# A decoder layer in a software pipeline: orders of their own for the four compute engines in the last full pass, and separate buffers for the FFN input

## The edit

ORDER becomes four lists, one for each engine. They have the old sequence without the steps in which that engine does nothing, and serve all passes but pass 15. Pass 15 gets four lists of its own, LAST_PE, LAST_ACT, LAST_DVE and LAST_POOL. The step counts of the semaphores and the alternation of the PSUM buffers follow the list of the pass. x2_hi and x2_lo become buffers of their own, and ScalarE's wait on the FFN product is gone. In the lists, S.wo and R.wo are the two output projections with their residual and statistics, S.xn and R.xn the norms behind them, B.cs the split of the context, B.ck its keys, B.cv its values, B.x1t and C.x2t the transposes of x1 and x2, B.cq the queries, C.ff the FFN product, C.res and C.nrm its residual and norm, B.n the scores for the row maxima, B.mt their transpose, B.s the scores for the softmax, B.o the products with the values and their normalisation, B.h the split of those.

```diff
-ORDER = ("B.cs A.n0 S.wo R.wo S.xn A.n1 B.cv0 C.x2t R.xn A.v C.ff A.n2 A.n3 X.x C.res B.x1t B.ck A.n4 A.n5 C.nrm B.cq0 "
-         "A.mt B.cq1 B.n0 A.s0 A.s1 B.n1 A.s2 B.n2 B.n3 X.qk B.cv1 B.mt A.o0 B.s0 B.s1 A.s3 B.o0 B.o1 B.h0 A.s4 B.s2 "
-         "B.h1 A.s5 B.s3 B.o2 B.h2 B.o3 A.o1 B.h3").split()
+PE_ORDER = ("A.n0 S.wo R.wo A.n1 B.cv0 C.x2t A.v C.ff A.n2 A.n3 B.x1t B.ck A.n4 A.n5 B.cq0 A.mt B.cq1 B.n0 A.s0 "
+            "A.s1 B.n1 A.s2 B.n2 B.n3 X.qk B.cv1 B.mt A.o0 B.s0 B.s1 A.s3 B.o0 B.o1 A.s4 B.s2 A.s5 B.s3 B.o2 B.o3 "
+            "A.o1").split()
...
+LAST_PE = ("S.wo R.wo B.ck B.x1t B.cv0 C.x2t B.cq0 C.ff B.cq1 B.n0 B.n1 B.n2 B.n3 B.cv1 B.mt B.s0 B.s1 B.o0 B.s2 "
+           "B.o1 B.o2 B.s3 B.o3").split()
+LAST_ACT = ("B.cs B.ck B.x1t B.cv0 C.x2t B.cq0 B.cq1 C.ff B.cv1 B.mt B.s0 B.s1 B.s2 B.h0 B.h1 B.s3 B.h2 B.h3").split()
+LAST_DVE = ("S.wo R.wo R.xn B.ck B.x1t S.xn C.x2t B.cq0 C.ff B.cq1 B.n0 B.n1 B.n2 B.n3 C.res C.nrm B.o0 B.o1 B.o2 "
+            "B.o3").split()
+LAST_POOL = ("R.wo B.cs S.wo C.res B.h0 B.h1 B.h2 B.h3 R.xn").split()
...
+FILLS = [{k: [s for s in order if s[0] in v] for k, v in SLOTS_OF.items()} for order in (PE_ORDER, LAST_PE)]
...
+LAST_STEPS = cross_steps(LAST_PE, LAST_ACT, LAST_DVE, LAST_POOL)
...
-        x2_hi, x2_lo = x1_hi, x1_lo
+        x2_hi = sb("x2_hi", [P, KD, T], F32R)
+        x2_lo = sb("x2_lo", [P, KD, T], F32R)
...
-            return b * len(STEPS[name]) + STEPS[name].index(step) + 1
+            steps = LAST_STEPS.get(name, STEPS[name]) if isinstance(b, int) and b == NB - 1 else STEPS[name]
+            return b * len(steps) + steps.index(step) + 1
...
-                for step in ORDER:
+                last_iteration[0] = isinstance(i, int) and i == NB - 1
+                for step in last if last_iteration[0] else order:
...
                 elif fill == "x1t":
                     wait(act, "pe_b", b, "x1t")
-                    if again:
-                        wait(act, "pe_c", b - 1, "ff")
                     nc.scalar.copy(x1_hi[:].rearrange("p k c -> p (k c)"), S[:, 0, :]).then_inc(s, 1)
```

More of the change, by code:

```diff
@@ L44 @@
 R_ALL = R_MAX + 1
-ORDER = ("B.cs A.n0 S.wo R.wo S.xn A.n1 B.cv0 C.x2t R.xn A.v C.ff A.n2 A.n3 X.x C.res B.x1t B.ck A.n4 A.n5 C.nrm B.cq0 "
-         "A.mt B.cq1 B.n0 A.s0 A.s1 B.n1 A.s2 B.n2 B.n3 X.qk B.cv1 B.mt A.o0 B.s0 B.s1 A.s3 B.o0 B.o1 B.h0 A.s4 B.s2 "
-         "B.h1 A.s5 B.s3 B.o2 B.h2 B.o3 A.o1 B.h3").split()
+PE_ORDER = ("A.n0 S.wo R.wo A.n1 B.cv0 C.x2t A.v C.ff A.n2 A.n3 B.x1t B.ck A.n4 A.n5 B.cq0 A.mt B.cq1 B.n0 A.s0 "
+            "A.s1 B.n1 A.s2 B.n2 B.n3 X.qk B.cv1 B.mt A.o0 B.s0 B.s1 A.s3 B.o0 B.o1 A.s4 B.s2 A.s5 B.s3 B.o2 B.o3 "
+            "A.o1").split()
+ACT_ORDER = ("B.cs B.cv0 C.x2t A.v C.ff X.x B.x1t B.ck B.cq0 A.mt B.cq1 A.s0 A.s1 A.s2 X.qk B.cv1 B.mt B.s0 B.s1 "
+             "A.s3 B.h0 A.s4 B.s2 B.h1 A.s5 B.s3 B.h2 B.h3").split()
+DVE_ORDER = ("A.n0 S.wo R.wo S.xn A.n1 C.x2t R.xn C.ff A.n2 A.n3 C.res B.x1t B.ck A.n4 A.n5 C.nrm B.cq0 B.cq1 B.n0 "
+             "B.n1 B.n2 B.n3 X.qk A.o0 B.o0 B.o1 B.o2 B.o3 A.o1").split()
+POOL_ORDER = ("B.cs S.wo R.wo R.xn X.x C.res B.h0 B.h1 B.h2 B.h3").split()
+LAST_PE = ("S.wo R.wo B.ck B.x1t B.cv0 C.x2t B.cq0 C.ff B.cq1 B.n0 B.n1 B.n2 B.n3 B.cv1 B.mt B.s0 B.s1 B.o0 B.s2 "
[4 more added lines that the diff above has]
+LAST_POOL = ("R.wo B.cs S.wo C.res B.h0 B.h1 B.h2 B.h3 R.xn").split()
 OFFSET = {"X": 2, "A": 1, "R": 0, "B": 0, "S": -1, "C": -1}
-NO_FILL = ("cs", "xn", "res", "nrm", "x", "h0", "h1", "h2", "h3")
 BY_BANK = ("ck", "cq0", "cq1", "qk")
 SLOTS_OF = {"A": "AXR", "B": "BSC"}
-FILLS = {k: [s for s in ORDER if s[0] in v and s[2:] not in NO_FILL] for k, v in SLOTS_OF.items()}
+FILLS = [{k: [s for s in order if s[0] in v] for k, v in SLOTS_OF.items()} for order in (PE_ORDER, LAST_PE)]
 LAST_READER = {"X.qk": "dve_x k_lo", "A.v": "act_a v", "A.mt": "act_a mt", "R.wo": "dve_r add", "S.wo": "dve_s add",
@@ L72, with steps_of @@
 S_BLOCKS = [("old", 0), ("old", 1), ("new", 0), ("old", 2), ("old", 3), ("new", 1)]
[L75 to L80, removed]
+def steps_of(order, stage, parts):
+    return [p for s in order if s[0] == stage for p in parts.get(s[2:], "").split()]
+PE_PARTS = {**{s[2:]: s[2:] for s in PE_ORDER}, **{s: f"{s}_bank0 {s}" for s in BY_BANK}}
@@ new lines, in cross_steps @@
+def cross_steps(pe, act, dve, pool):
+    return {
+        "pe_b": steps_of(pe, "B", PE_PARTS),
+        "act_b": steps_of(act, "B", {"cs": "c_hi", "ck": "k_hi0 k_hi1", "x1t": "x_hi", "cq0": "q0_bank0 q0", "cq1": "q1_bank0 q1",
+                                "cv0": "v0", "cv1": "v1", "mt": "mt",
+                                "s0": "e0", "s1": "e1", "s2": "e2", "s3": "e3",
+                                **{f"h{n}": f"o_hi{n}" for n in range(4)}}),
+        "dve_b": steps_of(dve, "B", {"ck": "k_lo0 k_lo1", "x1t": "x_lo", "cq0": "q_lo0_bank0 q_lo0", "cq1": "q_lo1_bank0 q_lo1",
+                                **{f"n{n}": f"m{n}" for n in range(4)},
+                                **{f"o{n}": f"turn{n} rec{n} den{n} out{n}" for n in range(4)}}),
+        "pool_b": steps_of(pool, "B", {"cs": "c_lo", **{f"h{n}": f"o_lo{n}" for n in range(4)}}),
+    }
@@ L83 @@
 STEPS = {
-    **{f"pe_{stage.lower()}": steps_of(stage) for stage in OFFSET},
-    "act_x": "x_hi q_hi k_hi".split(),
+    **{f"pe_{stage.lower()}": steps_of(PE_ORDER, stage, PE_PARTS) for stage in OFFSET if stage != "B"},
+    "act_x": steps_of(ACT_ORDER, "X", {"x": "x_hi", "qk": "q_hi k_hi"}),
     "dve_x": "q_lo k_lo".split(),
     "pool_x": ["x_lo"],
-    "act_a": ["v", "mt"] + [f"e{n}" for n in range(6)],
-    "dve_a": [f"m{n}" for n in range(6)] +
-             [f"{w}{n}" for n in range(2) for w in ("turn", "rec", "den", "even", "odd", "out")],
+    "act_a": steps_of(ACT_ORDER, "A", {"v": "v", "mt": "mt", **{f"s{n}": f"e{n}" for n in range(6)}}),
@@ L91 @@
+    "dve_a": steps_of(DVE_ORDER, "A", {**{f"n{n}": f"m{n}" for n in range(6)},
+                                       **{f"o{n}": f"turn{n} rec{n} den{n} even{n} odd{n} out{n}" for n in range(2)}}),
     "dve_r": "add stat0 stat1 aggr0 aggr1 norm0 norm1".split(),
     "pool_r": "veps rstd x1b".split(),
[L93 to L100, removed]
+    **cross_steps(PE_ORDER, ACT_ORDER, DVE_ORDER, POOL_ORDER),
     "dve_s": "add stat0 stat1 aggr0 aggr1 norm0 norm1".split(),
@@ L121, in build_layer @@
         ps = {st: [ctx.enter_context(nc.psum_tensor(f"ps_{st}{i}", [P, 2, 512], F32)) for i in range(2)] for st in "AB"}
+        last_iteration = [False]
         def slot(st, fill):
-            if fill in NO_FILL:
+            if f"{st}.{fill}" not in PE_ORDER:
                 return None
             pool = "A" if st in SLOTS_OF["A"] else "B"
-            return ps[pool][FILLS[pool].index(f"{st}.{fill}") % 2]
+            return ps[pool][FILLS[last_iteration[0]][pool].index(f"{st}.{fill}") % 2]
         def pair(name, shape):
@@ L263, in nothing, with run_iterations @@
             pass
-        def run_iterations(eng, before={}, **stages):
+        def run_iterations(eng, order, last, before={}, **stages):
             def iteration(i):
-                for step in ORDER:
+                last_iteration[0] = isinstance(i, int) and i == NB - 1
+                for step in last if last_iteration[0] else order:
                     b = i + OFFSET[step[0]]
@@ L419, in slot_free @@
             def slot_free(st, fill, b):
-                fills = FILLS["A" if st in SLOTS_OF["A"] else "B"]
-                pos, i = fills.index(f"{st}.{fill}"), b - OFFSET[st]
+                pool = "A" if st in SLOTS_OF["A"] else "B"
+                i = b - OFFSET[st]
+                fills = FILLS[last_iteration[0]][pool]
+                pos = fills.index(f"{st}.{fill}")
                 for _ in range(2 * len(fills)):
@@ L426, in slot_free @@
                     if pos < 0:
-                        pos, i = pos + len(fills), i - 1
+                        i = i - 1
+                        fills = FILLS[isinstance(i, int) and i == NB - 1][pool]
+                        pos += len(fills)
                     before = i + OFFSET[fills[pos][0]]
@@ L539, in b_ @@
                 S = slot("B", fill)
-                if fill in NO_FILL:
-                    return
                 slot_free("B", fill, b)
@@ L691, in _ @@
             pe.wait_ge(w_split, 2)
-            run_iterations(pe, {-1: constants_ready, 0: ffn_weight_ready}, X=x_step, A=a, R=r_, B=b_, S=s_, C=c_)
+            run_iterations(pe, PE_ORDER, LAST_PE, {-1: constants_ready, 0: ffn_weight_ready}, X=x_step, A=a, R=r_, B=b_, S=s_, C=c_)
         @block.scalar
@@ L831, in _ @@
             split_hi(1)
-            run_iterations(act, {-1: other_weights, 0: output_weights}, X=x_step, A=a, R=nothing, B=b_, S=nothing, C=c_)
+            run_iterations(act, ACT_ORDER, LAST_ACT, {-1: other_weights, 0: output_weights}, X=x_step, A=a, R=nothing, B=b_, S=nothing, C=c_)
         @block.vector
@@ L1054, in output_weights @@
```

(4 more changed lines are left out.)

## What the kernel has to compute

```python
x = layernorm(x + attn(x, Wq, Wk, Wv, Wo))                    # 16 heads of 16, causal, ALiBi
x = layernorm(x + xattn(x, ctx_768, Wq, Wk, Wv, Wo, bo))      # 16 heads of 64, 120 context rows
x = layernorm(x + tanh(x @ weight @ aux_weight1 @ aux_weight2 + bias))
```

## Where the time went without the edit

| | |
|---|---|
| time, median of 3 runs | 916.84 us (912.99 to 921.17) |
| profiled execution, its own time | 914.1 us |
| its span | 912.3 us |
| TensorE (PE) busy | 825.4 us (90% of the span) |
| VectorE (DVE) busy | 637.5 us (70%) |
| ScalarE (ACT) busy | 359.6 us (39%) |
| GpSimd (POOL) busy | 187.1 us (21%) |
| chain that ended last | PE 55%, DVE 20%, issue 9%, ACT 7% |

### One profiled run, no edit

The page is one execution under the profiler, slowest core; times in us unless marked ns, Lnnn a source line. Parts: engine busy times, 40 slices in busy tenths (PEclk is TensorE's granted clock), DMA queues, the critical chain, the costliest instruction groups (busy, mean ns, idle before and its releaser), DMA issues.

```text
span 912.3 us, 24220 instructions
## 1 busy us (share of the span) xinstructions
PE 825.4 (90%) x9200; PEld 686.4 (75%) x9200; DVE 637.5 (70%) x1183; ACT 359.6 (39%) x586; POOL 187.1 (21%) x215
## 2 busy tenths in 40 slices
PE   3557999999999999999999999999999999999874
PEld 3346878787878878787878878787878878786753
DVE  7226677686868777686868777686868777686642
ACT  2033434445262434445262434445262434434230
POOL 2002031222213031222213031222213031212111
PEclk9567999999999999999999999999999999999976
DMA  5651220404031220404031220404031230400000
GB/s 195 168 170 55 71 79 14 138 26 130 20 113 47 77 83 12 136 24 133 14 112 47 76 83 12 136 24 133 15 111 49 72 87 12 125 24 12 12 1 12
DMA packets 66640, 65.27 MB, mean 72 GB/s; under 512 B 9272, under 2 KB 62648, under 8 KB 66256
## 3 DMA queue, kind: packets, MB, share of 16 engines
q1 hardware_dynamic: 66608, 64.82, 23.7%
HBM read 43.53 MB, written 20.97 MB: 71 GB/s over the span
## 4 chain that ended last, share of the span: by engine, by line
PE 55%; DVE 20%; issue 9%; ACT 7%; SPq 3%; DMA 3%; DVEq 1%; POOL 0%; ACTq 0%; POOLq 0%
PE ps_B L414 17%; PE ps_A L414 8%; PE ps_B L627 5%; DVE nmax L878 5%; DVE r L840 3%; PE ps_A L517 3%; PE ps_B L607 3%; ACT p_old L745 3%; PE ps_A L508 3%; DMA q_st<-shift 3%; PE ps_B L564 2%; PE ps_A L466 2%; ACT p_x L799 2%; PE ps_B L441 2%; PE ps_A L488 2%
## 5 line engine op out<-in xcount | busy, mean ns | idle before, releaser
L878 DVE TENSOR_REDUCE nmax<-ps_A 128x4 f32<-128x1024 f32 (+1 forms) x96 | 114.1, 1216 | 19.4 <-PE ps_A L466 17.0
L1096 POOL TENSOR_TENSOR cq_lo<-x,cq_hi 128x512 fp32r<-128x512 f32 x32 | 41.1, 1285 | 416.0 <-ACT cq_hi L788 416.0
L769 ACT COPY cv<-ps_B 120x512 f32<-120x512 f32 x32 | 18.8, 586 | 165.5 <-PE ps_B L564 165.5
L466 PE MATMUL ps_A<-mask_b,ident_b 64*128 64x256 bf16 (+2 forms) x768 | 78.6, 283 | 0.0
L414 PE MATMUL ps_B<-w_xo_hi,cq_hi 128*128 128x256 f32 x256 | 73.5, 287 | 3.6 <-POOL cq_lo L1096 3.6
L943 DVE TENSOR_REDUCE nmax_x<-ps_B 128x8 f32<-128x960 f32 x64 | 71.1, 1151 | 7.6 <-PE ps_B L592 7.5
L627 PE MATMUL ps_B<-p_x,cv 120*32 120x256 f32 x1024 | 68.9, 386 | 7.5 <-ACT p_x L799 7.5
L799 ACT ACTIVATE p_x<-ps_B 120x1024 f32<-120x1024 f32 x64 | 64.6, 1027 | 27.6 <-PE ps_B L612 27.6
L414 PE MATMUL ps_B<-x_hi,w_xq_hi 128*128 128x256 f32 x256 | 74.4, 291 | 0.0
L949 DVE STREAM_TRANSPOSE turned<-ps_B 128x256 f32<-128x256 f32 x64 | 28.6, 447 | 65.0 <-PE ps_B L627 64.7
L745 ACT ACTIVATE p_old<-ps_A 128x1024 f32<-128x1024 f32 x64 | 63.7, 1021 | 21.4 <-PE ps_A L466 21.4
(11 more groups left out here) (149 smaller groups left out, 2208.8 us busy)
## 6 DMA issues: line engine op xcount, KB each, us to landing
q_st<-scr_q_hi SPq DMA_DIRECT2D x128, 64.0 KB, 2.1
k_st<-scr_k_hi SPq DMA_DIRECT2D x128, 64.0 KB, 2.1
x_T<-in_xT SPq DMA_DIRECT2D x16, 256.0 KB, 3.1
scr_q_hi<-q_hi SPq DMA_DIRECT2D x16, 256.0 KB, 3.2
scr_q_lo<-q_lo SPq DMA_DIRECT2D x16, 256.0 KB, 3.4
scr_k_hi<-k_hi SPq DMA_DIRECT2D x16, 256.0 KB, 3.5
scr_k_lo<-k_lo SPq DMA_DIRECT2D x16, 256.0 KB, 3.7
q_st<-scr_q_lo SPq DMA_DIRECT2D x64, 64.0 KB, 2.1
```

The costliest lines, as they stand in the source:

```text
L466: mm = nc.tensor.matmul(diag, ident_b[rows, part, :], mask_b[rows, which, part, 0:per, sub], start=False, stop=True, skip_group_check=True)
L878: nc.vector.tensor_reduce(dst, src, AX.X, ALU.max, negate=True).then_inc(s, 1)
L1096: nc.gpsimd.tensor_tensor(lo, o_raw[n % 2][:], hi.bitcast(F32), ALU.subtract).then_inc(sems["pool_b"], 1)
```

## Expected

Everything was taken to be decided in pass 15, between 840 and 889 us, by TensorE's idle and VectorE's holes: 916.84 − 1.6 − 0.9 = 914.3, with a small clock share 914.0 us, range 908.5 to 919.

## On the chip

Change in run time: -0.6%.

The changed kernel takes 911.04 us (median of 13 runs, 908.42 to 914.93) against 916.84 us (13 runs, 912.62 to 921.73): ratio 0.994, 95% interval 0.9916 to 0.9964. That is 3.3 to 7.7 us, with 5.5 us in the middle, about twice the 2.8 us that were forecast.

What follows compares the result with a forecast made beforehand.

Steps and rivals of the forecast that it cites:

- First stretch: Pass 15, output projection (846 us) to query projection (858.4): keys, value and query products fill TensorE's idle; gain 1.6 us.
- Second stretch: Pass 15, four head groups: VectorE's 2.7 us hole before group 2 becomes 1.5 us before group 1; net gain 0.9 us.
- No effect on the other passes: Passes before pass 15: they keep their order, and dropping ScalarE's wait on the FFN product costs them nothing.
- The clock: 870 to 880 us: granted clock 0.60, costing some 4 us, stays; if it goes, another 3 to 4 us are won.
- The other side: Low clock arrives earlier, covering the query projection's second half and all after: 3 to 6 us more, about 919 us.

## Looking back

### Why the range held and the gain was twice as large

**The main cause.** The change won 5.3 ± 0.7 us in the mean of all runs (911.4 against 916.7 us), in two parts. The new order took 2.6 us of waits out of pass 15: in the traces it lasts 46.63 in place of 49.23 us, and with the waits of both kernels filled by idle products, at the same granted clock of 0.96, 44.60 in place of 47.17 us. The other part is the clock: a run of the changed kernel spends 71.4 ± 1.8 us at the low clock (worked out as 2 × (1 − mean granted clock) × span of the run) in place of 78.0 ± 1.1, and a us there costs 0.33 us of time, which makes 2.2 ± 0.7 us. The remaining half us is within the error. What in the change brought the clock part is not shown: with the separate buffers alone and the old order a run spends 72.4 ± 2.7 us there, which the runs do not tell apart from the 71.4.

**First stretch, forecast as 1.6 us: right.** The forecast was that the context keys would lie under the layer norms, and the value and query products under the splits of x2. From the residual to the first row maximum the time fell from 19.56 to 17.89 us, 1.67 us. The kernel with the new order in this half alone has the same 17.89 us. The filled kernels give 1.68 us (19.58 to 17.90). The forecast left 1.2 us of idle and 0.5 us of waits for PSUM buffers; the trace has 1.0 and 0.4, so 1.9 of the 3.3 us of idle went, and 0.2 of them did not reach the time.

**Second stretch, forecast as 0.9 us: right, with some luck in the sum.** The forecast was a hole of 1.5 us in place of one of 2.7 us between the normalisations of the head groups on VectorE. The trace of the changed kernel has these lines of VectorE at the start of head groups 0, 1 and 2, the last directly behind the normalisation of group 1:

```profile
880.40 0.45 DVE L976 STREAM_TRANSPOSE turned<-ps_B 128x256 f32<-128x256 f32 x1 [4.86 <-PE ps_B L656]
...
883.92 0.45 DVE L976 STREAM_TRANSPOSE turned<-ps_B 128x256 f32<-128x256 f32 x1 [1.62 <-PE ps_B L656]
...
885.73 0.44 DVE L976 STREAM_TRANSPOSE turned<-ps_B 128x256 f32<-128x256 f32 x1
```

The hole is 1.62 us, and the stretch won 0.92 us (23.71 to 22.79), 0.73 with this half alone and 0.90 with the waits filled (21.64 to 20.74). The terms were less exact than the sum. In the kernel before, group 2 starts at 885.26 us and group 0 here:

```profile
878.82 0.45 DVE L949 STREAM_TRANSPOSE turned<-ps_B 128x256 f32<-128x256 f32 x1 [8.66 <-PE ps_B L627]
```

From the start of group 0 to that of group 2 it was thus 6.44 us before and 5.33 after, 1.11 won for 1.2 forecast. Behind it 0.37 were lost for 0.3 forecast: group 2 was normalised at 887.6 us, but ScalarE split it only from 888.13, behind the exponentials of scores 3. And 0.18 us that were not in the forecast were won ahead of group 0.

**No effect on the other passes: right.** The forecast was that ScalarE's wait, once dropped, costs and wins nothing there. From VectorE's residual at 130 us to the one at 797 us (132 and 799 after) thirteen passes took 667.3 us before and 667.1 after. With separate buffers and the old orders the kernel is 2.4 ± 1.1 us faster in the mean, which looks like an effect; with idle products in TensorE's waits of pass 15 in both, the same comparison gives 0.2 ± 0.8 us. So the other passes do not pay for the buffers or gain by them, but less time at the low clock through them, when the waits are not filled, is not excluded.

**The clock, forecast as 0.3 us: mis-sized, it is 2.2 us.** The forecast took one trace, saw a granted clock of 0.60 from 870 to 880 us with the thin stretch of row maxima ahead of it, and let that stay as it was. In the trace of after it did stay (0.53 there). The price was too high too: the forecast put the 8 us at the low clock there at some 4 us of time, and at 0.33 us each they are 2.6; when filled waits took some 7 us of low clock from the stretch around them, it became 2.1 us shorter.

The error was to take what one run shows for what all runs pay. Over many runs the time at the low clock is a spread, 78 us in the mean before, and what TensorE does in the waits of pass 15 moves it. This was shown by putting 42 products that nobody reads into those waits of the old kernel: the time at the low clock fell from 78.0 to 65.9 us and the time from 916.7 to 912.2 us, with all waits left as they were. The traces hold most of the low clock elsewhere, though: 44 to 54 us in the first 100 us, 10 to 14 at the end and 4 to 10 in pass 15, of which the filling took 6. Filling is shown to give back time at the low clock; that taking waits out does the same is likely, and not shown.

The Trainium skill, in "TensorE: Matmul & The Clock Gate", section "Part 1: The HAM clock gate", says that the half rate is the state in which the array's clock rests and that activity lifts it, and that one and the same kernel runs a different number of matmuls at the half rate from run to run. Both agree with the runs: putting products into waits took 12 us off the low clock, and the runs of the kernel before have mean clocks from 0.948 to 0.968, with spans longer by 0.36 us for each us at the low level.

**The other side, some 3 to 6 us lost by a low clock that comes earlier: did not come.** The low clock did come earlier in the trace of after, in the pass ahead (0.97 there, 1.5 us), but that pass holds the same instructions in both kernels, and the mean over runs went down and not up. The kernel before with its waits filled has the same dip in that pass (0.97, 50.58 us), with the old order and the old buffers.

**What stays open:** whether the new order or the separate buffers bring the part of the clock, and if the order, which of its halves; where in a run the 6 of the 12 us at the low clock lay that filling took away outside pass 15; and whether the last half us is anything.

### What to carry to other kernels

In a pipeline of stages, the last passes lack the stages that filled TensorE's waits; give them an order of their own, with the work that has its inputs early laid under the norms and splits, and count the gain chain by chain, which here held to 0.1 us in each stretch, though less well term by term. When a change alters what TensorE does around its waits, add a term for the clock, and read its size from the mean clock and span of many runs. A pair of profiled runs can differ by more than the change (here the profiled run after was 0.8 us slower, and the median 5.8 us faster), so compare the pieces that the change touches, at the same granted clock.

### What was not expected of the hardware

42 products without a use, laid into waits of TensorE in the last full pass, made the kernel 4.5 us faster (916.7 to 912.2 us), and 39 in the changed kernel made that 3.0 ± 0.8 us faster (911.4 to 908.5). Over the runs of one kernel a us at the low clock goes with 0.33 us of time, less than the half us that a TensorE always busy would lose at half its clock.
